# Layer 0 in six full-height tiles plus a split rest, and dummy matmuls through the gathers

**Profile.** How to read it: one execution, slowest core, us unless ns; L and a number is a source line. 1 busy time by engine, 2 the same in 40 slices (tenths; PEclk the granted TensorE clock), 3 DMA queues, 4 the chain that set the end, 5 groups by cost and what they waited for, 6 DMA issues and landing times.

```text
span 197.6 us, 2934 instructions; the slowest of 8 cores (193.5 to 197.6 us)
## 1 busy us (share of the span) xinstructions
PE 184.1 (93%) x836; PEld 140.2 (71%) x836; DVE 149.2 (76%) x462; ACT 101.6 (51%) x327; POOL 133.3 (67%) x144
## 2 busy tenths in 40 slices
PE   6763789999998999999999999999999999999995
PEld 2553278785646777777767777787888888887994
DVE  6959017299967989897998989799989989984001
ACT  5810637763434555565655636575566566692011
POOL 4757899758625586767888585888778788883000
PEclk9999559999999999999999999999999999999999
DMA  6599601688878600007992000000000000000000
GB/s 116 105 294 316 254 4 30 91 204 214 173 163 215 164 9 2 0 5 176 288 419 103 2 3 0 0 0 0 0 5 0 0 0 2 0 2 5 0 0 3
DMA packets 4879, 16.63 MB, mean 84 GB/s; under 512 B 1504, under 2 KB 2066, under 8 KB 4383
## 3 DMA queue, kind: packets, MB, share of 16 engines
q1 hardware_dynamic: 3950, 16.23, 29.9%
q0 software_dynamic: 480, 0.12, 0.5%
q10 hardware_dynamic: 432, 0.07, 0.5%
HBM read 16.00 MB, written 0.43 MB: 83 GB/s over the span
## 4 chain that ended last, share of the span: by engine, by line
PE 68%; DMA 14%; DVE 5%; POOL 4%; SPq 4%; issue 3%; ACT 2%
PE y_ps L874 15%; PE y_ps L873 14%; PE y_ps L877 14%; DMA l_right<-x_rows 11%; PE x_ps L846 8%; PE y_ps L928 5%; PE g_ps L888 4%; POOL l_right L422 4%; DMA l_right<-in_tbl,ids_sb 2%; PE y_ps L803 2%; SPq L379 2%; PE y_ps L783 1%; DVE acc L721 1%; SPq L377 1%; DMA ids_sb<-in_ids 1%
## 5 line engine op out<-in xcount | busy, mean ns | idle before, releaser
L540 ACT ACTIVATE scaled<-y_ps,x_t 128x128 f32<-128x128 f32 x256 | 73.2, 371 | 59.2 <-PE y_ps L877 58.5
L721 DVE SCALAR_TENSOR_TENSOR acc<-y_ps,x_t,acc 128x128 f32<-128x128 f32 x336 | 93.2, 340 | 10.1 <-PE y_ps L877 9.4
L454 POOL TENSOR_TENSOR scaled<-scaled 128x512 f32<-128x512 f32 x48 | 61.9, 1290 | 33.0 <-ACT scaled L540 31.8
L873 PE MATMUL y_ps<-w_hi,x_hi 128*128 128x512 f32 (+1 forms) x160 | 74.1, 463 | 0.3 <-ACT x_hi L530 0.3
L877 PE MATMUL y_ps<-w_hi,x_lo 128*128 128x512 f32 (+1 forms) x160 | 61.8, 386 | 0.6 <-DVE x_lo L686 0.6
L874 PE MATMUL y_ps<-w_lo,x_hi 128*128 128x512 f32 (+1 forms) x160 | 61.8, 386 | 0.0
L873 PEld LDWEIGHTS y_ps<-w_hi,x_hi 128*128 128x128 f32 x160 | 30.1, 188 | 11.0 <-issue 2.7
L874 PEld LDWEIGHTS y_ps<-w_lo,x_hi 128*128 128x128 f32 x160 | 30.1, 188 | 10.1 <-issue 4.8
L877 PEld LDWEIGHTS y_ps<-w_hi,x_lo 128*128 128x128 f32 x160 | 30.0, 188 | 6.9 <-DVE x_lo L686 1.0
L846 PE MATMUL x_ps<-products,w_sb 117*128 117x512 f32 (+1 forms) x56 | 26.1, 547 | 1.0 <-DVE products L680 0.7
L680 DVE TENSOR_TENSOR products<-l_left,l_right 117x512 f32<-117x512 f32 (+1 forms) x28 | 24.1, 860 | 0.9 <-DMA l_right<-x_rows 0.7
(11 more groups left out here) (131 smaller groups left out, 158.2 us busy)
## 6 DMA issues: line engine op xcount, KB each, us to landing
l_right<-x_rows SPq DMA_DIRECT2D x6, 546.0 KB
w_sb<-in_w SPq DMA_DIRECT2D x1, 2496.0 KB, 13.8
g_sb<-in_w SPq DMA_DIRECT2D x2, 512.0 KB, 12.5
l_right<-x_rows SPq DMA_DIRECT2D x3, 312.0 KB
l_right<-x_rows SPq DMA_DIRECT2D x3, 273.0 KB
g_sb<-in_w SPq DMA_DIRECT2D x1, 768.0 KB, 13.7
x_place<-in_wt SPq DMA_DIRECT2D x1, 768.0 KB, 8.2
g_sb<-in_w SPq DMA_DIRECT2D x1, 704.0 KB, 14.7
```

What stands on the lines that cost most here:

```text
L454: nc.gpsimd.tensor_tensor(total, total, scaled[:, k, n, :], ALU.add).then_inc(pool_step, 1)
L540: end = nc.scalar.activation(scaled[:, g % 2, i, m * H:(m + 1) * H], y_ps[:, (NBANK * g + n) % YRING, m * H:(m + 1) * H], ACT.Copy, scale= ...
L721: nc.vector.scalar_tensor_tensor(into, y, x, into, ALU.mult, ALU.add).then_inc(stepped, 1)
L873: mm(out, hi, w1_hi[:, cols], start=True, stop=False)
```

**Old kernel.**

| | before |
|---|---|
| time, median of 3 runs (lowest to highest) | 199.24 us (198.38 to 200.99) |
| the profiled execution: its time / span of its slowest core | 199.5 / 197.6 us |
| mean granted TensorE clock, by core | 0.965 to 0.991 |
| busy share of the span: PE, DVE, ACT, POOL | 93%, 76%, 51%, 67% |
| PE busy from 50 to 60 us, from 60 to 80 us | 9.07 of 10, 19.86 of 20 us |
| DVE busy from 40 to 45 us | 4.85 of 5 us |
| share of the DMA engines busy, 40 to 45 us | 0.86 |
| last reads of chunk 2: issued, landed | 41.9 us, 62.9 us |

**Computes.**

```python
e = jnp.stack([tbl_0[ids[:, 0]], ..., tbl_38[ids[:, 38]]], axis=1)      # (1024, 39, 16)
X0 = Xi = e
for W, b in Ws:                                   # 3 layers of 128 outputs
    Wr = W.reshape(H, F0_, Fi)
    Xi = jnp.einsum('hjk,bjd,bkd->bhd', Wr, X0, Xi) + b[None, :, None]
    res.append(Xi.sum(axis=2))
h = jnp.concatenate([jnp.concatenate(res, axis=1), dense_ctx], axis=1)
h = jnp.maximum(h @ W_top1 + b_top1, 0.0)
h = jnp.maximum(h @ W_top2 + b_top2, 0.0)
y = h @ W_top3
```

**Change tried.** The products of layer 0 are stacked to the full 128 rows: 3 x 39 rows and 11 rows of a fourth shift, in six tiles. What is left are 4 shifts for up to 10 fields, at most 40 rows. In the first two chunks they form a seventh tile of 2 x 39 rows in fp32. In chunks 2, 3 and 4 the 40 rows are loaded three times, as 120 rows; ScalarE rounds them to fp32r, GpSimd takes the rounded part off one copy, the weights are split in the same way once, and one fp32r matmul takes the tile in. Each chunk's reads are issued in more transfers: 14 in place of 9 for chunk 1 and 12 in place of 6 for the later ones. The tables of weights have 8 slots of 128 rows in place of 7 of 117. The dummy matmuls before the turns are now one of 512 columns after each of the lookups' results 4 to 8, and then six (384, 384, 384, 384, 256, 128 columns), one after each gather from the ninth to the fourteenth; the four dummy matmuls behind the turns are gone. The numbers written to DRAM, the accumulation of layer 1 and the tail are as they were.

```diff
-NT0 = (F // 2 + 1 + ND - 1) // ND
+NT0 = 6
+REST = ND * NT0
+PART = 128 - ND * F
+TURNS = F - 2 * REST + 1
+SIDE = (F - 1) // 2 + 1 - PART + 1
+NL = TURNS * SIDE
+LO_ROWS, HI_ROWS, LO_WEIGHTS = slice(0, NL), slice(NL, 2 * NL), slice(2 * NL, 3 * NL)
+NLR = 2 * F
 P0 = ND * F
-ROWS = F + ND * NT0
+NT_FIRST = NT0 + 1
+STACK = NT0
+SLOTS = NT0 + 2
...
-LATER = Plan({(0, 1): (0,), (0, 4): (1,), (0, 7): (2,), (1, 2): (3,), (1, 6): (4,), (2, 1): (5,), (2, 6): (6,)},
-             {(0, 4): (0,), (0, 8): (1,), (1, 3): (2,), (1, 8): (3,), (2, 2): (4,), (2, 7): (5,), (3, 1): (6,)},
-             (3, 3), (3, 4), (3, 6))
+def tiles(q):
+    return NT_FIRST if q < 2 else NT0
+def multiplied(q, t=None):
+    return sum(tiles(p) for p in range(q)) + (tiles(q) if t is None else t + 1)
+SECOND = Plan({(0, 7): (0,), (0, 9): (1,), (1, 1): (2,), (1, 2): (3,), (1, 4): (4,), (1, 6): (5,), (1, 7): (STACK,)},
+              {(1, 0): (0,), (1, 2): (1,), (1, 4): (2,), (1, 6): (3,), (1, 7): (4, 5), (1, 8): (STACK,)},
+              None, None, (1, 9), (1, 9), (1, 9))
+LATER = Plan({(0, 1): (0,), (0, 4): (1,), (0, 7): (2,), (1, 2): (3,), (1, 6): (STACK,), (2, 1): (4,), (2, 6): (5,)},
+             {(0, 4): (0,), (0, 8): (1,), (1, 3): (2,), (1, 8): (3,), (2, 5): (4,), (2, 7): (STACK,), (3, 1): (5,)},
+             (1, 8), (2, 0), (3, 3), (3, 4), (3, 6))
...
-WARM_ROWS = (8, 9)
-WARM = 4
+WARM_KEPT = (4, 5, 6, 7, 8)
+WARM_ROWS = ((9, 384), (10, 384), (11, 384), (12, 384), (13, 256), (14, 128))
...
+                    for c0, c1 in ROUNDS:
+                        sp.dma_start(l0_left[c0:c1, q % 2, 0:w], x0_rows[q][0:c1 - c0, :]).then_inc(l0_loaded[q][0], 16)
...
+                for i, (c0, c1) in enumerate(ROUNDS):
+                    sp.dma_start(l0_right[q][c0:c1, t0:t1, :],
+                                 bass.AP(x0_rows[q], (NT0 * i + t0) * w, [[w, c1 - c0], [w, t1 - t0], [1, w]])
                                  ).then_inc(l0_loaded[q][k], 16)
...
+            def load_rest(q):
+                w = WIDTH[q]
+                if q == 1:
+                    for i in range(2):
+                        sp.dma_start(l0_right[q][F * i:F * (i + 1), STACK, :], x0_rows[q][REST + i:REST + i + F, :]).then_inc(rest_loaded[q], 16)
+                    return
+                sp.dma_start(rest_left[0:3 * NL, q % 2, 0:w], bass.AP(x0_rows[q], PART * w, [[0, 3 * TURNS], [w, SIDE], [1, w]])
+                             ).then_inc(rest_loaded[q], 16)
+                for rows in (LO_ROWS, HI_ROWS, LO_WEIGHTS):
+                    sp.dma_start(l0_right[q][rows, STACK, :], bass.AP(x0_rows[q], (PART + REST) * w, [[w, TURNS], [w, SIDE], [1, w]])
+                                 ).then_inc(rest_loaded[q], 16)
...
+                if q is not None and due(way.split_lo, r, range(NBANK), 0):
+                    w = WIDTH[q]
+                    pool.wait_ge(rest_hi_made, q - 1)
+                    nc.gpsimd.tensor_tensor(rest_split[LO_ROWS, 0:w], products[LO_ROWS, STACK, 0:w], rest_split[LO_ROWS, 0:w].bitcast(fp32),
+                                            ALU.subtract).then_inc(rest_split_made, 1)
...
+            def split_rest_hi(q):
+                w = WIDTH[q]
+                act.wait_ge(rest_multiplied, q - 1)
+                nc.scalar.activation(rest_split[0:3 * NL, 0:w], products[0:3 * NL, STACK, 0:w], ACT.Copy).then_inc(rest_hi_made, 1)
...
+            nc.scalar.activation(w0_split[0:3 * NL, :], w0_sb[0:3 * NL, STACK, :], ACT.Copy).then_inc(w0_hi_made, 1)
...
+                        if due(way.split_hi, r, act_banks(g), n):
+                            split_rest_hi(q)
...
+            nc.vector.tensor_scalar(w0_rest[0:3 * NL, :], w0_sb[0:3 * NL, STACK, :], lo_weight[0:3 * NL, 0:1], None, ALU.mult).then_inc(w0_rest_made, 1)
...
+            dve.wait_ge(w0_hi_made, 1)
+            dve.wait_ge(w0_rest_made, 1)
+            nc.vector.scalar_tensor_tensor(w0_split[0:3 * NL, :], w0_split[0:3 * NL, :].bitcast(fp32), lo_weight[0:3 * NL, 1:2], w0_rest[0:3 * NL, :],
+                                           ALU.mult, ALU.add).then_inc(w0_split_made, 1)
...
-            for n in WARM_ROWS:
+            for n in WARM_KEPT:
+                pe.wait_ge(small_kept, n)
+                warm(1, y_ps[:, 0, :], N)
+            for n, width in WARM_ROWS:
                 pe.wait_ge(gathered[n - 1], 16)
-                warm(1, y_ps[:, 0, :], N)
-            pe.wait_ge(gathered[12], 16)
-            warm(1, y_ps[:, 0, :])
...
-            warm(WARM)
...
-                pe.wait_ge(products_made, multiplied(q, t))
-                end = mm(x1_ps[:, 0:WIDTH[q]], w0_sb[:, t, :], products[:, t, 0:WIDTH[q]], start=t == 0, stop=t == NT0 - 1)
-                if t == NT0 - 1:
-                    end.then_inc(x1_made, 1)
+                out = x1_ps[:, 0:WIDTH[q]]
+                last = tiles(q) - 1
+                if t == STACK and q > 1:
+                    pe.wait_ge(w0_split_made, 1)
+                    pe.wait_ge(rest_split_made, q - 1)
+                    mm(out, w0_split[0:3 * NL, :], rest_split[0:3 * NL, 0:WIDTH[q]], start=False, stop=False)
+                else:
+                    pe.wait_ge(products_made, multiplied(q, t))
+                    rows, slot = (NLR, STACK + 1) if t == STACK else (128, t)
+                    end = mm(out, w0_sb[0:rows, slot, :], products[0:rows, t, 0:WIDTH[q]], start=t == 0, stop=t == last)
+                    if t == last:
+                        end.then_inc(x1_made, 1)
```

More of the change, by code:

```diff
@@ L73 @@
 B_FIRST = W_FIRST // D
-LOADS = {1: (0, 3, NT0)}
+LOADS = {1: (0, 3, NT_FIRST)}
+ROUNDS = [(F * i, min(F * (i + 1), 128)) for i in range(ND + 1)]
 W1_PARTS = ((0, 2), (2, 4), (4, 7), (7, 10))
@@ L219, in build @@
         wt1_sb = x0_place[:, 0:3 * M1].rearrange("k (z m) -> k z m", z=3)
-        wt1d_sb = x0_place[0:D, 3 * M1:4 * M1]
+        wt1d_sb = x0_place[:, 3 * M1:4 * M1]
         x0_t = sb("x0_t", [128, NT, F])
-        w0_sb = sb("w0_sb", [P0, NT0, H])
+        w0_sb = sb("w0_sb", [128, SLOTS, H])
+        w0_split = sb("w0_split", [128, H], fp32r)
+        w0_rest = sb("w0_rest", [128, H])
+        lo_weight = sb("lo_weight", [128, 2])
         w1_hi = sb("w1_hi", [H, F * H], fp32r)
@@ L232, in build @@
         b1_rows = sb("b1_rows", [128, H])
[L235 to L243, removed]
+        l0_left = sb("l0_left", [128, 2, N])
+        rest_left = sb("rest_left", [128, 2, N])
+        l0_right_all = sb("l0_right", [128, 2, NT_FIRST * N])
+        l0_right = [l0_right_all[:, q % 2, 0:NT_FIRST * w].rearrange("p (t n) -> p t n", t=NT_FIRST) for q, w in enumerate(WIDTH)]
+        products_all = sb("products", [128, NT_FIRST * N])
+        products = products_all[:, :].rearrange("p (t n) -> p t n", t=NT_FIRST)
+        rest_split = sb("rest_split", [128, N], fp32r)
+        eye_wrap = sb("eye_wrap", [128, ROWS])
+        spread = sb("spread", [128, 1 + NT_FIRST, 128], fp32r)
+        x0_hi = sb("x0_hi", [128, W_FIRST], fp32r)
+        x0_lo = sb("x0_lo", [128, W_FIRST], fp32r)
         x1_hi = sb("x1_hi", [H, 2, N], fp32r)
@@ L282, in build @@
         bc_banks = (z3_ps, mlp_ps, g_ps[:, :], x1_ps[:, :], z3_ps, mlp_ps)
-        first_left_ps = g_ps[0:P0, 0:W_FIRST]
-        first_right_ps = [bank[0:P0, W_FIRST * h:W_FIRST * (h + 1)] for bank in (z3_ps, mlp_ps, x1_ps) for h in range(2)] + [g_ps[0:P0, 0:W_FIRST]]
+        first_left_ps = g_ps[:, 0:W_FIRST]
+        first_right_ps = [bank[:, W_FIRST * h:W_FIRST * (h + 1)] for bank in (z3_ps, mlp_ps, x1_ps) for h in range(2)] + [g_ps[0:NLR, 0:W_FIRST]]
         x1_first_ps = z3_ps
@@ L325, in build @@
         spread_made = sem("spread_made")
+        x0_cleared = sem("x0_cleared")
         x0_hi_made = sem("x0_hi_made")
@@ L330, in build @@
         bias_scaled = sem("bias_scaled")
+        rest_loaded = [None] + [sem(f"rest_loaded{q}") for q in range(1, Q)]
+        rest_multiplied = sem("rest_multiplied")
+        rest_hi_made = sem("rest_hi_made")
+        rest_split_made = sem("rest_split_made")
+        lo_weight_made = sem("lo_weight_made")
+        w0_rest_made = sem("w0_rest_made")
+        w0_hi_made = sem("w0_hi_made")
+        w0_split_made = sem("w0_split_made")
         l0_loaded = [[]] + [[sem(f"l0_loaded{q}_{k}") for k in range(len(LOADS.get(q, (0, NT0))) - 1)] for q in range(1, Q)]
@@ L666, in multiply @@
                     dve.wait_ge(first_left_kept, 1)
-                    dve.wait_ge(first_spread, min(3 + t - t % 2, 1 + NT0))
+                    dve.wait_ge(first_spread, min(3 + t - t % 2, 1 + NT_FIRST))
+                elif t == STACK:
+                    dve.wait_ge(rest_loaded[q], 16 * (2 if q == 1 else 4))
                 elif t in LOADS.get(q, (0,)):
                     k = LOADS.get(q, (0,)).index(t)
-                    dve.wait_ge(l0_loaded[q][k], 16 * ND * (1 + (k == 0)))
-                if t == 0 and q == 1:
+                    dve.wait_ge(l0_loaded[q][k], 16 * len(ROUNDS) * (1 + (k == 0)))
+                if q == 1:
```

(57 more changed lines are left out.)

81 lines of the change are left out of this document (48 added, 33 removed).

**Estimate beforehand.** It took TensorE as the bound from 60 us to the tail, and before that the chain through gathers, turns and first layer-0 chunk. 1.6 + 2.4 - 0.5 = 3.5 us saved gave 195.7 us, range 193.8 to 198.4.

**Outcome.** Change in run time: +2.9%.

| | before | changed |
|---|---|---|
| median of 4 runs (lowest to highest) | 199.07 us (198.38 to 200.99) | 204.9 us (204.76 to 205.0) |
| ratio to the kernel before, 95% interval | | 1.029 (1.024 to 1.034) |
| span of the slowest core, of the fastest | 197.6, 193.5 us | 203.2, 199.5 us |
| granted clock by core | 0.965 to 0.991 | 0.983 to 0.991 |

What follows compares the result with a forecast made beforehand.

Steps and rivals of the forecast that it cites:

- Against this stand about 0.5 us: Before layer 1: weight split ahead of VectorE's first accumulation (busy 4.85 of 5 us) plus six more transfers per chunk cost 0.5 us.
- The single pass: Layer-0 leftover tile, chunks 2 to 4: one fp32r pass (0.24 us) replaces an fp32 tile (0.86 us), saving 1.6 us together.
- The full clock in the turns: Sixteen turns before layer 0: earlier dummies hold the clock, turns fall from 3.60 to about 1.8 us; 2.4 us with fewer dummies.
- The transfers: Chunk reads: six more transfers per chunk, issued while chunk 2's reads are still late; part of the 0.5 us loss.
- The way to a slower kernel: Before layer 1: clock falls, six dummies take 7 us, turns slip 2 us, chunk-2 load stalls TensorE over 2 us; 201 us.
- The prediction's two gains: Layer-0 tiles of chunks 2 to 4, 1.6 us, and the turns at full clock with fewer dummies, 2.4 us.

**Why the prediction was wrong.**

It said 195.7 us, 3.5 us faster; measured were 204.9 us against 199.07 us, a ratio of 1.029.

**The main cause.** The change puts a `tensor_scalar` of VectorE, 120x128 numbers from SBUF to SBUF, right where GpSimd runs ten subtractions without a gap. VectorE got no turn until the last one ended: the instruction took 4.7 to 7.0 us on the eight cores, and `x1_lo` of the first chunk came that much later. This is the low part of layer 0's result, which layer 1 reads. TensorE stood idle for 1.9 to 4.2 us, and its granted clock fell, to 0.52 from 40 to 45 us on the slowest core. From the first matmul of layer 1 to its first contraction (the matmul that takes up the first group's result) it took 28.3 to 31.7 us in place of 24.2 us. With this one instruction on ScalarE the kernel took 200.22 us, a ratio of 1.000; with GpSimd pausing once for it, it took 0.27 to 1.15 us and the ratio was 1.002; and the same kind of instruction put into the kernel before, its result unused, took up to 6.25 us and made that kernel 206.55 us in its one run, 1.6 us of it through a fallen clock in the tail, as two cores of the kernel before show it without the instruction. When both of the change's VectorE instructions were out of the way of GpSimd's series, the stretch to the first contraction took 24.3 us.

**The step that failed: "Against this stand about 0.5 us: the split of the layer-0 weights goes in front of VectorE's first accumulation".** The half microsecond covered the split and the transfers together, and nothing in the profile gave its size. The size was wrong by more than ten times: moving the first of the split's two VectorE instructions away took the ratio from 1.029 to 1.000, some 5.8 us. The place was only half right. The first of the two stands ahead not just of the accumulation but of x1_lo, for which TensorE waits. And nothing in the prediction set VectorE's work against GpSimd's, while the profile before showed GpSimd in one unbroken series at just that time:

```profile
25.02 12.09 POOL L432 TENSOR_TENSOR w_lo<-g_sb,w_hi 128x512 fp32r<-128x512 f32 x10
```

This should have raised the question of what VectorE shares with GpSimd. The second instruction costs too: with only the first moved away it took up to 2.13 us, and moving it to the third group of layer 1 brought the ratio from 1.000 to 0.992 (0.988 to 0.997).

**The single pass, 1.6 us, "all on the path".** Right in mechanism and nearly in size, but most of its gain was given back. Groups that trade an fp32 tile of 512 columns for an fp32r pass took 8.47 us in place of 8.99 us. But the other groups of layer 1 became 0.07 to 0.15 us slower, since an 8-byte buffer in front of the layer-1 weights moved all that lies behind it: a group with no layer-0 tile took 7.38 us in place of 7.24 us. With the buffers back at the places that they had within 512 bytes, it took 7.24 us, the three groups with the single pass were shorter by 0.60, 0.60 and 0.29 us, and the stretch from the first contraction to the last took 117.75 us in place of 119.33 us. No term of the prediction stood for the loss by the buffers' places, up to 1.2 us over all groups.

**The full clock in the turns, 2.4 us.** The step said that dummy matmuls through the gathers keep the clock up for the turns, the 16 transposes ahead of layer 0, and that fewer dummies follow them. The clock did what was said: 1.00 from 20 to 40 us on the slowest core, and the turns took 1.91 to 1.94 us on all eight cores, against 3.60 us on the slowest core before. From the first turn to the start of layer 1 it took 8.5 to 8.6 us on all cores, against 10.7 us on the slowest core before: 2.1 us, near the 2.4 us. But before, three cores turned in over 3 us and four in 1.9 us, and those four gained some 0.35 us only. And the turns start when the last gather is in, which on the slowest core was 26.92 us in place of 25.99 us, so that layer 1 began there at 35.48 us in place of 36.67 us. What the dummies are worth for the kernel's time stays open. With the old ones put back beside the moved multiply, the ratio was 1.002 in place of 1.000, with intervals that overlap; but there the second VectorE instruction still stood beside GpSimd's series and ate up what an earlier start brings. It was not tried with that instruction out of the way.

**The transfers.** "Six more transfers per chunk" were feared for chunk 2. It is five more for chunk 1 and six for the later ones. In the changed kernel VectorE did not stand idle for these reads before its layer-0 multiplies on any core (0.7 us on the slowest core before), nor with both VectorE instructions out of the way, so they cost nothing that a trace shows.

**The way to a slower kernel** that was named, a fallen clock and late reads for 201 us, is not the one that came: the clock did fall, but behind a blocked VectorE. Without that block, without the second one and with the buffers at their old places the changed kernel took 196.08 us, a ratio of 0.985 (0.976 to 0.994), that is 3 us (1 to 5 us) less than the kernel before. In the profiled executions the slowest core took 194.4 us in place of 197.6 us: it began layer 1 1.3 us earlier and went through the groups in 1.9 us less. The prediction's two gains come to 4.0 us, so they were of the right order, and what turned the forecast around was the size of one loss, and a second loss that had no term.

**What to carry to other kernels.**

Ahead of putting a small VectorE instruction on the path, look at what GpSimd does at that time: a `tensor_scalar` from SBUF to SBUF may wait for the end of GpSimd's whole series, however small it is. The same multiply on ScalarE, or one pause of GpSimd for it, brought the ratio from 1.029 back to 1.000 and 1.002. When a change adds a buffer, compare a stretch whose instructions are the same in both kernels; if its time moved, look at where the operands start before blaming the new instructions. And an idle time of TensorE may have to be charged with the half clock that follows it: here 4.17 us of it cost 7.5 us, while after waits of 2.0 us the clock fell on one core of four.

**What the hardware showed that was not expected.**

- VectorE's `tensor_scalar` of 120x128 fp32, SBUF to SBUF, took 0.27 us with GpSimd idle and 4.7 to 7.0 us beside GpSimd's unbroken fp32 subtractions of about 1.2 us each. It was let in only when these paused or ended. A `scalar_tensor_tensor` of that size with two operands in SBUF took 0.35 us with that series over and up to 2.45 us beside it. In one kernel it got in between two instructions of the series on all eight cores; in another it was held past the end of the series and past three more of GpSimd's instructions.
- The same fp32r matmuls of 512 columns ran 1.9% slower (7.38 in place of 7.24 us for a group) with the same instructions, clock and chip, by where buffers start in SBUF. Moving the kernel before by 32 bytes for the streamed weights and by 64 bytes for all behind them made it 1.1% slower (0.4 to 1.7%). Bringing back the streamed weights alone gave 0.04 us of the group's 0.14 us; which of the other buffers gives the rest is open.
